# The prelude of a state-space stage on eight cores: reordered round by round, its sums copied from two banks, its block matrices laid out by DMA

### What does this kernel compute?

```python
H, P, N, G, K, CS = (64, 64, 128, 8, 4, 32)
proj = input_states @ in_proj_w.T
gate, h_BC, dt = ...
h_BC = silu(causal depthwise conv1d(h_BC, K taps) + conv_b)
hidden, Bx, Cx = ...
A, dt2 = -exp(A_log), softplus(dt + dt_bias)
A_cum = jnp.cumsum(A_c, axis=-1)
L = jnp.exp(_segsum(A_c))
Gm = jnp.einsum('bcihn,bcjhn->bcijh', C_c, B_c)
Yd = jnp.einsum('bcijh,bcjhp->bcihp', Gm * L, hid_c)
decay = jnp.exp(A_cum[..., -1:] - A_cum)
state = jnp.einsum('bclhn,bclhp->bchpn', B_c * decay, hid_c)
Yoff = jnp.einsum('bclhn,bchpn->bclhp', C_c, state) * jnp.exp(A_cum)
yg = (Yd + Yoff + D * hid) * silu(gate)
out = (norm_w * yg * rsqrt(mean(yg * yg) + eps)) @ out_proj_w.T
```

### What was edited?

- The exponential's table is brought in at the end of the stage before. ScalarE's first copy of x (x_hi) and GpSimd's x_lo move from the start of the stage to steps 1 and 2.
- dt is no longer stored with its bias: ScalarE takes the absolute value with the bias straight from the bank, and VectorE the positive part.
- Round 0 runs ahead of round 1 on every engine: projection, tap, silu, scores, exponentials, combining. The first turned sum goes to bank BC, the others to OUT; each is copied as soon as its own wait allows.
- The blocks of rounds 0 and 1 too are placed by DMA, over matrices cleared with a memset; spread_out is gone from VectorE.
- In the steps, the silu of B and C of a round stands behind the copy of the hidden values of the next step, the projection of B and C behind the output, and GpSimd's weight part ahead of the combining.

```diff
@@ -1180,6 +1181,7 @@
...
             act.activation(gate[:, :, :].rearrange("p t n -> p (t n)"), psum[:, GATE, :], ACT.Sigmoid).then_inc(gate_ready, 1)
+            sh.bring_in(act, ACT.Exp)
             norm.scalar(act)
@@ -1429,6 +1431,7 @@
...
         cum_bank = lambda r: (HT, OUT)[r]
+        sums_bank = lambda n: OUT if n else BC
         block = Programs()
@@ -1448,10 +1451,7 @@
...
-            if r < BATCH_ROUNDS:
-                eng.wait_ge(mat_done, r + 1)
-            else:
-                eng.wait_ge(blocks_landed, 16 * QUAD * (r - BATCH_ROUNDS + 1))
+            eng.wait_ge(blocks_landed[r % 2], 16 * QUAD * (r // 2 + 1))
@@ -1485,11 +1485,14 @@
...
                 sp.wait_ge(comp_done, r + 1)
-                sp.wait_ge(y_mm, STEPS * (r - 1))
+                if r < BATCH_ROUNDS:
+                    sp.wait_ge(mat_cleared, BATCH_ROUNDS)
+                else:
+                    sp.wait_ge(y_mm, STEPS * (r - 1))
                 for c in range(QUAD):
...
                     sp.dma_start(mat[own, r % 2, :, own],
-                                 comp[own, r % 2].rearrange("p t h n -> p (t h) n")).then_inc(blocks_landed, 16)
+                                 comp[own, r % 2].rearrange("p t h n -> p (t h) n")).then_inc(blocks_landed[r % 2], 16)
@@ -1504,6 +1507,7 @@
...
             load_sums(2)
+            place_blocks(0)
             for i in range(RING_IN, NPAIR + 1):
@@ -1512,6 +1516,8 @@
...
                     load_sums((i - 1) // SB + 2)
+                if i == RING_IN + 1:
+                    place_blocks(1)
                 if i % STEPS == 0 and BATCH_ROUNDS <= i // STEPS < NQ:
@@ -1538,7 +1544,7 @@
...
                 if r == BATCH_ROUNDS:
-                    pe.wait_ge(dt_biased, 1)
+                    pe.wait_ge(copied, 1)
                 elif r > BATCH_ROUNDS:
@@ -1555,9 +1561,10 @@
...
                     for t in range(NT):
-                        mm = pe.transpose(psum[:, OUT, (n * NT + t) * SH:(n * NT + t + 1) * SH], src[:, t * P:(t + 1) * P],
+                        mm = pe.transpose(psum[:, sums_bank(n), (n * NT + t) * SH:(n * NT + t + 1) * SH], src[:, t * P:(t + 1) * P],
                                           sh.ident[0:SH, 0:SH])
-                mm.then_inc(turned, 1)
+                    if n != 1:
+                        mm.then_inc(turned, 1)
@@ -1623,29 +1630,26 @@
...
             def step(i, exists):
-                if not is_early(i):
+                if i > 0 and not is_early(i):
                     project_x(i)
-                if i == 0:
-                    turn_sums()
-                for r in at(i, 2 * STEPS):
-                    project_bc(r)
                 if exists(1):
...
                     project_step(i, 1, Z).then_inc(z_mm, 1)
-                if i == 0:
-                    for r in range(BATCH_ROUNDS):
-                        spread_sums(r)
-                        group_scores(r)
+                if i in (1, 2):
+                    group_scores(i)
                 if i == NPAIR + 1:
...
                     output(i - 2)
+                for r in at(i, 2 * STEPS):
+                    project_bc(r)
                 for r in at(i, 2 * STEPS - 1):
-                    group_scores(r)
+                    if r > BATCH_ROUNDS:
+                        group_scores(r)
                 if is_early(i + 1):
@@ -1655,8 +1659,13 @@
...
             mm.then_inc(dt_mm, 1)
-            for r in range(BATCH_ROUNDS):
-                project_bc(r)
+            project_bc(0)
+            project_x(0)
+            turn_sums()
+            spread_sums(0)
+            group_scores(0)
+            project_bc(1)
+            spread_sums(1)
             pipeline(NPAIR, step, 2)
@@ -1703,10 +1712,8 @@
...
             def step(i, exists):
-                if exists(0) and not is_early(i):
+                if exists(0) and i > 0 and not is_early(i):
                     x_tap(i)
-                for r in at(i, 2 * STEPS):
-                    bc_tap(r)
                 if exists(1):
@@ -1714,6 +1721,12 @@
...
                         make_w_hi(i + 1, 0)
+                    if i == 1:
+                        bc_silu(1)
+                        bc_tap(BATCH_ROUNDS)
+                    for r in at(i, 2 * STEPS - 1):
+                        if r > BATCH_ROUNDS:
+                            bc_silu(r)
                     q = (i - 1) % RING_OUT
@@ -1724,10 +1737,9 @@
...
                     act.activation(flat(sq[:, i % 2]), flat(yg[:, i % 2]), ACT.Square).then_inc(sq_done, 1)
+                if i == BATCH_ROUNDS:
+                    bc_silu(i)
                 if exists(0):
-                    if i == 0:
-                        for r in range(BATCH_ROUNDS):
-                            exponentials(r, 1)
                     act.wait_ge(conv, i + 1)
@@ -1736,31 +1748,37 @@
...
                     make_w_hi(i + 1, 1)
-                if is_early(i + 1):
+                if i >= 1 and is_early(i + 1):
                     x_tap(i + 1)
+                if i == 1:
+                    act.activation(whole(x.hi), whole(x.feat), ACT.Copy).then_inc(x_hi_made, 1)
+                if i >= BATCH_ROUNDS:
+                    for r in at(i, 2 * STEPS):
+                        bc_tap(r)
                 if i % SB == (2 if i < SB else 1) and (i // SB + 1) * BATCH_ROUNDS < NQ:
                     exponentials((i // SB + 1) * BATCH_ROUNDS, BATCH_ROUNDS)
-                for r in at(i, 2 * STEPS):
-                    bc_silu(r)
             k.wait(act)
-            act.activation(whole(x.hi), whole(x.feat), ACT.Copy).then_inc(x_hi_made, 1)
             link(act.activation(neg_a[:, :], k.head[:, 1:2], ACT.Exp))
             act.wait_ge(dt_mm, 1)
-            act.activation(dt_f[:, :], psum[0:SH, BC, 0:TOK], ACT.Identity, bias=k.head[:, 0:1]).then_inc(dt_biased, 1)
-            act.wait_ge(dt_biased, 1)
-            link(act.activation(a_f[:, :], dt_f[:, :], ACT.Abs))
+            act.activation(a_f[:, :], psum[0:SH, BC, 0:TOK], ACT.Abs, bias=k.head[:, 0:1]).then_inc(abs_made, 1)
+            act.wait_ge(abs_made, 1)
             link(act.activation(a_f[:, :], a_f[:, :], ACT.Exp, scale=-1.0))
             act.activation(a_f[:, :], a_f[:, :], ACT.Ln, bias=1.0).then_inc(log_done, 1)
-            for r in range(BATCH_ROUNDS):
-                bc_tap(r)
+            bc_tap(0)
+            x_tap(0)
+            for n, dst in enumerate((acum, to_last, dt)):
+                act.wait_ge(turned, 1 if n == 0 else 2)
+                act.activation(dst[:, :, :].rearrange("p t h -> p (t h)"), psum[:, sums_bank(n), n * NT * SH:(n + 1) * NT * SH],
+                               ACT.Copy).then_inc(copied, 1)
             sh.bring_in(act, ACT.Silu)
-            act.wait_ge(turned, 1)
-            for n, dst in enumerate((acum, to_last, dt)):
-                act.activation(dst[:, :, :].rearrange("p t h -> p (t h)"), psum[:, OUT, n * NT * SH:(n + 1) * NT * SH],
-                               ACT.Copy).then_inc(copied, 1)
-            for r in range(BATCH_ROUNDS):
-                bc_silu(r)
+            bc_silu(0)
+            sh.bring_in(act, ACT.Exp)
+            exponentials(0, 1)
+            bc_tap(1)
+            exponentials(1, 1)
+            sh.bring_in(act, ACT.Silu)
+            x_tap(1)
             pipeline(NPAIR, step, 2)
@@ -1807,14 +1825,19 @@
...
             def step(i, exists):
+                if is_split(i + 1):
+                    make_w_lo(pool, i + 1, 0)
+                if i == BATCH_ROUNDS:
+                    pool.wait_ge(x_hi_made, 1)
+                    pool.tensor_tensor(whole(x.lo), whole(x.feat), whole(x.hi), ALU.subtract).then_inc(x_lo_made, 1)
+                    scores_dt(i)
                 for r in at(i, STEPS):
                     combine(r)
-                if is_split(i + 1):
-                    make_w_lo(pool, i + 1, 0)
                 if exists(2) and i - 2 < NPAIR - 1:
...
                 for r in at(i, 2 * STEPS - 1):
-                    scores_dt(r)
+                    if r > BATCH_ROUNDS:
+                        scores_dt(r)
                 if i in (1, 2):
@@ -1822,8 +1845,7 @@
...
             pool.memset(sq_sum[:, :, :], 0.0).then_inc(sq_added, 1)
-            pool.wait_ge(x_hi_made, 1)
-            pool.tensor_tensor(whole(x.lo), whole(x.feat), whole(x.hi), ALU.subtract).then_inc(x_lo_made, 1)
+            pool.memset(mat[:, 1], 0.0).then_inc(mat_cleared, 1)
             k.first.wait(pool)
@@ -1831,14 +1853,14 @@
...
                                    ALU.mult).then_inc(eye_made, 1)
-            for r in range(BATCH_ROUNDS):
                 take_off(r)
             pool.wait_ge(copied, 3)
+            scores_dt(0)
+            combine(0)
             for r in range(BATCH_ROUNDS):
-                scores_dt(r)
-            for r in range(BATCH_ROUNDS):
-                combine(r)
                 take_off(BATCH_ROUNDS + r)
+            scores_dt(1)
+            combine(1)
             pipeline(NPAIR, step, 2)
```

(46 more changed lines are left out.)

### Where does the old version spend its time?

One profiled execution on the slowest core, in us unless ns is written; L12 is line 12 of the kernel. 1 busy time (PEld: TensorE's weight loads), 2 busy tenths in 40 slices (PEclk: granted clock), 3 DMA queues, 4 the chain that ended last, 5 costly groups with the idle time before them and its releaser, 6 DMA issues. The chain is left out here.

```text
span 439.2 us, 6870 instructions; the slowest of 8 cores (428.1 to 439.2 us)
## 1 busy us (share of the span) xinstructions
PE 380.1 (87%) x2336; PEld 295.5 (67%) x2336; DVE 300.8 (68%) x790; ACT 234.1 (53%) x530; POOL 183.2 (42%) x156
## 2 busy tenths in 40 slices
PE   7949787977798588799999999999999569997993
PEld 5623322666586467687888898888885469976772
DVE  2599999889665828996886877654379895635112
ACT  3898877021202077647688589575156546743220
POOL 0089999644100034867875956731105340000000
PEclk9969999999555598788888888888799998999897
DMA  6699100049500055212557364330049610000000
GB/s 160 217 243 324 31 0 1 1 98 319 180 3 2 0 153 145 92 51 46 127 138 147 84 156 96 114 80 25 1 122 302 148 24 1 1 0 1 0 0 13
DMA packets 28023, 40.06 MB, mean 91 GB/s; under 512 B 16092, under 2 KB 18044, under 8 KB 26877
## 3 DMA queue, kind: packets, MB, share of 16 engines
q1 hardware_dynamic: 27989, 39.62, 33.4%
HBM read 37.83 MB, written 0.21 MB: 87 GB/s over the span
## 5 line engine op out<-in xcount | busy, mean ns | idle before, releaser
L1854 DVE SCALAR_TENSOR_TENSOR s_acc<-psum,s_conv,s_acc 128x255 f32<-128x255 f32 (+2 forms) x96 | 38.8, 474 | 18.5 <-ACT s_acc L1672 18.5
L397 POOL TENSOR_TENSOR m_drive<-m_dtu,m_b_all 128x1024 f32<-128x1024 f32 x15 | 36.2, 2423 | 21.6 <-DVE m_dtu L650 21.6
L526 PE MATMUL psum<-m_read,ident 128*128 128x512 f32 x64 | 33.3, 647 | 12.0 <-DVE m_read L674 12.0
L1605 PE MATMUL psum<-s_ring_out,s_yg 128*128 128x256 f32 x128 | 37.3, 445 | 1.0 <-DVE s_yg L1909 1.0
L663 DVE TENSOR_TENSOR_SCAN m_state<-psum,m_drive 128x1024 f32<-128x1024 f32 x16 | 36.5, 2283 | 0.6 <-ACT psum L592 0.6
L592 ACT ACTIVATE psum<-m_dt,m_a 128x255 f32<-128x255 f32 x64 | 26.6, 462 | 9.7 <-DVE m_state L663 9.7
L1605 PEld LDWEIGHTS psum<-s_ring_out,s_yg 128*128 128x128 f32 x128 | 27.6, 224 | 5.8 <-issue 1.6
L526 PEld LDWEIGHTS psum<-m_read,ident 128*128 128x128 f32 x64 | 11.4, 197 | 26.9 <-DVE m_read L674 17.8
L1523 PE MATMUL psum<-x_feat,s_ring_in 128*128 128x256 f32 x96 | 28.4, 449 | 0.0
L1672 ACT ACTIVATE s_acc<-psum,s_conv 128x256 f32<-128x256 f32 x32 | 16.3, 559 | 19.2 <-PE psum L158 12.5
L211 PE MATMUL psum<-ones 128*128 128x128 f32 x138 | 20.8, 314 | 6.2 <-DVEq L1262 5.0
(11 more groups left out here) (378 smaller groups left out, 1088.7 us busy)
## 6 DMA issues: line engine op xcount, KB each, us to landing
s_ring_in<-in_s_w_in SPq DMA_DIRECT2D x32, 256.0 KB, 3.9
x_w_gu<-in_x_w_gu SPq DMA_DIRECT2D x1, 4224.0 KB
s_ring_out<-in_s_w_out SPq DMA_DIRECT2D x16, 256.0 KB, 4.3
x_w_dn<-in_x_w_dn SPq DMA_DIRECT2D x1, 2112.0 KB
f_d_w<-in_f_d_w SPq DMA_DIRECT2D x2, 1024.0 KB, 10.6
m_b_all<-m_bc_dram SPq DMA_DIRECT2D x4, 512.0 KB, 6.9
s_w_bc<-in_s_w_bc SPq DMA_DIRECT2D x1, 2048.0 KB, 9.8
a_w_q<-in_a_w_q SPq DMA_DIRECT2D x1, 2048.0 KB, 15.3
```

Source lines behind the costliest of these rows:

```text
L397: return eng.tensor_tensor(drive[:, n % SLOTS, :, :], dtu[:, :, :], b_all[:, n, :].unsqueeze(1).broadcast_to([P, MC, TOK]), ALU.mult)
L526: mm = pe.matmul(psum[:, Y + h, :], sh.ident[:, :], read[:, n % 2, part, :].rearrange("p m n -> p (m n)"), start=False, stop=n == MS - 1, ...
L1605: mm = pe.matmul(bank(OUT)[:, t, :], yg[:, i % 2, f, t * P:(t + 1) * P], w_out[:, i % RING_OUT, f, :], start=i == 0 and t == 0 and f == 0, ...
L1854: ins = v.scalar_tensor_tensor(out=dst[:, f, back:SEQ], in0=bank(b)[:, f, 0:SEQ - back], scalar=k.conv[:, row, SK - 1 - back:SK - back], i ...
```

### What were the times without the change?

| | before |
|---|---|
| device time, median (lowest to highest) of 3 | 443.5 us (441.84 to 444.21) |
| time of the profiled execution | 440.85 us |
| its span on the slowest core (core 4) | 439.2 us |
| spans of the 8 cores | 428.1 to 439.2 us |
| granted clock of TensorE, core 4, whole span | 0.852 |
| busy: PE, DVE, ACT, POOL | 87%, 68%, 53%, 42% |
| granted clock of core 4 at 154 to 162, 162 to 170, 170 to 178, 178 to 190 us | 0.98, 0.82, 0.81, 0.72 |
| PE busy in the same stretches | 6.57 of 8, 7.57 of 8, 5.25 of 8, 10.88 of 12 us |
| one convolution of a tile pair on VectorE, one silu of ScalarE | 2.43, 0.63 us |
| x_hi copy at 156.61, dt's bias at 158.79 (both ScalarE) | 0.63, 0.47 us |
| first turning of the running sum on TensorE | from 163.56 us |

### What did the forecast say?

TensorE was taken to bound the stage: 1.5 us won by the first block product, with the later waits of 0.8 and 0.5 together 2.8, less 0.2, so 2.6 off 443.5. Likeliest 440.9 us, range 437.5 to 444.3.

### Faster or slower?

The edit cost 1.1% of the run time.

The changed kernel took 447.84 us (median of 7 runs, 446.06 to 449.78) where the kernel before took 441.89 us (7 runs, 441.44 to 444.21) on the same chip. The ratio is 1.0113, with a 95% interval of 1.0069 to 1.0157: slower by about 1.1%, outside the forecast range of 437.5 to 444.3 us.

A forecast was written before the change was run, and what follows sets the result against it.

The forecast's parts named there:

- The later waits of 0.8 and 0.5 us go too, less 0.2 us for small new waits: TensorE's waits for a gated product (0.8) and GpSimd's weight part (0.5) vanish; total 2.8 us, less 0.2, gives 2.6.
- The replay of the queues in the prediction: Prelude replay that put the first block product at 183.4 instead of 184.87 us, 1.5 us won.
- TensorE as the bound, and 5.1 us to be won at most: From 156.63 to 184.87 us TensorE's work is nearly one queue; hardly more than its 5.1 us of stage waits can be won.
- The shorter chain of dt: Prelude: table load (1.28 us) moved out, x_hi copy (0.63) later, bias (0.47) folded in; sums copied near 162.5, not 165.12.
- The first block product 1.5 us earlier: End of the prelude: first block product at 183.4 instead of 184.87 us.
- TensorE's wait ahead of the first turning of x: Prelude: TensorE idle about 1.7 us, since step 1's last tap now stands before the first silu in ScalarE's queue.
- the spread matrix: Prelude: TensorE, its order now strict, idle about 1.0 us for the first spread matrix.
- The wait for the silu of B and C: Prelude: TensorE idle about 1.5 us for sum, convolution (2.43), table load (1.28) and silu (0.63).
- The prelude's gain: The 1.5 us won up to the first block product, counted towards 2.6 us off the whole time.
- Blocks by DMA: Spreading out, 3.12 us each, leaves VectorE; its transfers should land long before the product asks for them.
- The wait of 1.1 us for the block matrix: TensorE's wait for VectorE's block matrix, 1.1 us, part of the 5.1 us of waits inside the stage.
- The other side: 446 us: first turning and scores of rounds 1, 2 each cost some 2 us, DMA queue as much; slower by over 0.5%: 0.12.

The follow-up runs named there:

- the third comparison: Changed kernel 447.87 us, and the changed kernel with the three step moves of rounds 4 to 7 undone 445.52, against the kernel before, 452.16, on a third chip.

### Why was the prediction wrong?

- **The main cause.** A round is two steps, and each step has one product of its values with the block matrix; these block products are counted 0 to 15 here. The change moved the projection and the last tap of B and C of a round from the start of a step to its end. VectorE works in order: it idled 3.74 us in front of the convolution of B and C, and the low part of z's weights, the gated product and the next convolution stood behind it. TensorE then waited for the weights (3.1 us in three waits at clock 0.81), and on five of the six cores that stood at 0.81 the granted clock fell to 0.50 after the longest. The step between block products 5 and 6 took 11.08 us there instead of 7.86, and 9.77 on the core whose clock stayed. With projection and tap put back alone the kernel ran at 0.9989 of the time before (0.9967 to 1.0011), where the one with only the projection put back, on the same chip, ran at 1.0156 and the changed one, on the first chip, at 1.0113; with only VectorE's weight part put ahead of the late convolution it ran at 0.9967 (0.9937 to 0.9996); and the same late order, put on the old kernel, made it 1.0242 (1.0201 to 1.0283).
- **"The later waits of 0.8 and 0.5 us go too, less 0.2 us for small new waits": the step that failed.** The wait of 0.8 us for a gated product, between products 1 and 2, became 1.1 us: it stands behind the convolution of B and C of round 3, for whose late tap VectorE idled 1.14 us. The wait of 0.5 us for GpSimd's weight part went. But for the new waits 0.2 us was allowed, and the steps between products 5 and 6, 7 and 8, and 9 and 10 cost 3.2, 0.4 and 0.9 us, 4.5 in all. The replay of the queues in the prediction ends at the first block product, and the code moved in the steps is run again every second step.
- **TensorE as the bound, and 5.1 us to be won at most: true of the waits, wrong as a picture.** The prediction counted the waits that were there and took the steps after the prelude as fixed. That few waits showed there did not mean that there was room: before, in the step between products 5 and 6, VectorE's convolution of B and C was over only 1.43 us ahead of the input of the weight part, and the weight part ended at 234.65 us for products that began at 235.17.
- **The shorter chain of dt: right.** The sums were to be copied near 162.5 us, 5.9 us after the start of the stage; on the slowest core they were copied 6.1 us after it, against 8.5 before.
- **The first block product 1.5 us earlier: met by some cores, and in part by luck.** Before, it came 28.25 us after the start of the stage on every core at clock 0.81. After, it came at 26.5 us on two of them, 27.3 and 27.5 on two, and 29.1 on two, the slowest among them. TensorE's wait ahead of the first turning of x was as forecast (1.6 us, 1.7 forecast), and so, on the slowest core, was that for the spread matrix (0.9 us, 1.0 forecast; 1.3 on one of the best). The wait for the silu of B and C was 0.3 us or less on these cores instead of 1.5. Not counted were a wait of up to 1.0 us for the running sum, one of up to 0.4 us for x's weights by DMA, and the clock: between these waits it stayed at 0.81 on the two best cores, fell to 0.50 once on the next two, and twice on the last two.
- **The prelude's gain was given back at once.** The prediction counted the prelude's end at the first block product. But the scores of round 2 no longer ran ahead of it: they fell into the next step, with a wait of 0.4 us, and that step took 11.58 us instead of 10.40, and the next, with the wait of 1.1 us for the gated product, 8.50 instead of 7.82. Of the 1.7 us won on the best cores nothing was left two products later. A kernel with all three moves in the steps undone for rounds 4 to 7 (projection, tap and silu of B and C) kept these two steps as long, and one longer by 0.9 us between products 9 and 10, as GpSimd's combining, moved back by the change, then lay beside VectorE's weight part. At clock 0.81 its stage took 152.9 to 153.9 us against 151.9 before and 156.6 to 159.2 with the change, and the medians of whole cores at equal clock were within 1.2 us of those before (429.0 to 429.6, 440.8 to 440.3, 448.6 to 449.8 us).
- **Blocks by DMA: no cost was seen.** They were sent at 174.71 us for a product at 187.36, and no wait names them. The wait of 1.1 us for the block matrix went with the spreading out (3.12 and 2.61 us of VectorE). No run put the spreading out back, so its share was not timed.
- **The other side was named with the wrong cause.** The slow case was put at 446 us, by waits in the prelude and in the DMA queue. The time came out there and 1.8 us beyond, by the steps.

The Trainium skill, page "PSUM — Partial Sum Buffer", section "Engine vs sequencer instructions", says that the queues of ScalarE, VectorE and GpSimd are strict FIFO. The trace agrees: in the step between products 5 and 6 of the changed kernel the weight part's input was made by ScalarE by 237.3 us, and the part started only at 240.63, when the convolution was done. By that rule every instruction moved later in one queue has to be priced with all that stands behind it in the queue that consumes it.

### What carries over to other kernels?

When a producer is moved later in one engine's program, look in the consumer's program for what stands behind the instruction that will now wait, and price that; the moved work itself may have slack while its followers have none. Replay one full period of a pipeline after its prelude, since a loss there comes back in every round. A swap in the consumer's queue, urgent work ahead of the late one, is a cheap test, and here it also brought the time back (ratio 0.9967).

### What did the runs show of the hardware?

A wait of TensorE can cost more than its length. At clock 0.81 the same wait of 1.67 us made a step 1.9 us longer on the core whose clock stayed, and 3.2 us longer on the five whose clock fell to 0.50 after it. At clock 1.00 the changed kernel, on core 0 of the third chip, stood still for 4.3 us in the step between products 5 and 6, and the clock then stayed at 0.50 (1.2 GHz) for some 6 us, with TensorE busy again; that step took 13.67 us. The columns are the window, its length, the busy time (instructions) of TensorE, its weight loads, VectorE, ScalarE and GpSimd, and the granted clock, DMA share and GB/s:

```profile
232.00:234.00 2.00, 0.00 (x0) 0.00 (x0) 2.00 (x7) 1.52 (x4) 1.38 (x2) 0.98 0.96 258
234.00:236.00 2.00, 0.43 (x2) 0.46 (x3) 2.00 (x4) 1.43 (x3) 0.87 (x1) 0.50 1.33 141
236.00:238.00 2.00, 2.00 (x11) 2.00 (x11) 2.00 (x7) 0.63 (x1) 1.24 (x1) 0.50 0.28 50
238.00:240.00 2.00, 2.00 (x8) 1.64 (x7) 0.36 (x1) 1.61 (x3) 0.05 (x1) 0.50 1.01 168
240.00:242.00 2.00, 2.00 (x13) 1.68 (x13) 0.13 (x1) 0.03 (x1) 0.00 (x0) 0.81 0.20 54
```

A faster clock made these waits longer, but not the loss larger. A step late in the stage, without long waits, took 6.2 us at 1.00 and 7.3 us at 0.81, while the convolution on VectorE takes 2.43 us at either, so more of the late chain is laid bare: waits for the weights of 3.1 us at 0.81, 10.7 us in three waits at 1.00. But the kernel before has long waits at 1.00 too, 5.2 us in all for GpSimd's weight part and 3.5 us for the gated product on one core; the changed kernel has none for the first and 2.1 us for the second. From product 0 to product 15 the changed kernel was 4.4 to 6.1 us over before at 1.00 (122.2 to 123.2 us against 117.1 and 117.8) and 6.3 us over at 0.81 (130.0 against 123.7).

VectorE's weight part of 0.69 us took 1.57 us where an instruction of GpSimd had started before it: it ran from 271.72 to 273.29 us, and GpSimd's from 271.46 to 272.74 (core 0, the three moves undone). Where VectorE's started first, it kept its 0.69 us, and GpSimd's took 1.55 us instead of 1.05 (core 6 of the changed kernel, 228.75 and 228.80 us). The Trainium skill, page "SBUF — State Buffer", section "SBUF: two separate sides", says that VectorE and GpSimd share one pair of ports, held for the whole instruction by the one that starts first, and that a VectorE instruction with two inputs in SBUF takes it against a GpSimd instruction that reads SBUF. The traces agree: these instructions are of that kind, and in either case the one that came second is the longer.

The same kernel before took 441.9, 433.8 and 452.2 us on three chips. Single cores of it differed by 20 us with their mean clock (429.6 us near 0.91, 449.8 near 0.82), more than three times the effect studied here; without sorting by clock the third comparison would have said that the changed kernel is the faster one.
